# Joint norms with the first batch's tiles normalised on ScalarE and the second batch's on VectorE

## The diff under test

In a norm of two parts ScalarE writes the eight normalised tiles of the first batch, and VectorE those of the second. For an RMS norm ScalarE computes `Copy(x * rstd)` and starts each half when GpSimd has its rstd. For a layer norm it computes `Identity(x * rstd + nmr)`, where nmr = -mean * rstd is one new VectorE instruction of 128x8, placed after the third group of statistics, and ScalarE waits for it before its first tile. TensorE waits for the first batch's tiles on a semaphore of their own, still before the second batch's; the residual add of the first batch waits on it as well. ScalarE's evictions stand behind its eight tiles. The norms of one part are as before.

```diff
+        nmr = sb("nmr", [P, NT])
...
+            split = len(parts) > 1
...
                     for k, part in enumerate(parts):
                         if part.dst is not None:
+                            ready = ntok_first if split and k == 0 else ntok_in
                             for t in range(NT):
-                                pe.wait_ge(ntok_in.sem, ntok_in.take())
+                                pe.wait_ge(ready.sem, ready.take())
                                 tr = nc.tensor.transpose(bank_tiles(4 * k + 2, t), NTOKk[k][:, t, :],
...
                         for h in range(NH):
                             statistics(k, part, range(4 * h, 4 * h + 4))
+                            if split and not rms and (k, h) == (1, 0):
+                                dve.wait_ge(rstd_first.sem, rstd_first.take(NH))
+                                nc.vector.scalar_tensor_tensor(nmr[:, :], mvk[0][:, :, 0], -1.0, rstdk[0][:, :],
+                                                               ALU.mult, ALU.mult).then_inc(shift_first.sem, 1)
                     for k, part in enumerate(parts):
-                        for h in range(NH):
-                            normalise(k, part, range(4 * h, 4 * h + 4))
+                        if not split or k > 0:
+                            for h in range(NH):
+                                normalise(k, part, range(4 * h, 4 * h + 4))
                     for k, part in enumerate(parts):
                         if part.residual is not None:
-                            dve.wait_ge(res_in.sem, res_in.take(NT))
+                            ready = ntok_first if split and k == 0 else res_in
+                            dve.wait_ge(ready.sem, ready.take(NT))
                             nc.vector.tensor_tensor(part.residual, part.residual, NTOKk[k][:, :, :], ALU.add)
...
                 def _(pool):
                     for k in range(len(parts)):
+                        done = rstd_first if split and k == 0 else rstd_in
...
                 def _(act):
+                    if split:
+                        for t in range(NT):
+                            if rms:
+                                if t % 4 == 0:
+                                    act.wait_ge(rstd_first.sem, rstd_first.take())
+                                nc.scalar.activation(NTOKk[0][:, t, :], parts[0].source(0, t), ACT.Copy,
+                                                     scale=rstdk[0][:, t:t + 1]).then_inc(ntok_first.sem, 1)
+                            else:
+                                if t == 0:
+                                    act.wait_ge(shift_first.sem, shift_first.take())
+                                nc.scalar.activation(NTOKk[0][:, t, :], parts[0].source(0, t), ACT.Identity,
+                                                     scale=rstdk[0][:, t:t + 1], bias=nmr[:, t:t + 1])\
+                                    .then_inc(ntok_first.sem, 1)
```

More of the change, by code:

```diff
@@ L197, in mixed_layers_kernel @@
         res_in = flow("normalised_tile_for_residual")
+        rstd_first = flow("rstd_of_first_part_ready")
+        shift_first = flow("shift_of_first_part_ready")
+        ntok_first = flow("normalised_tile_of_first_part_ready")
         class Part:
@@ L230, in _ @@
                     ntok_in.settle(pe)
+                    if split and parts[0].dst is not None:
+                        ntok_first.settle(pe)
                 @block.vector
@@ L280, in _ @@
                         f.settle(dve)
+                    if split and not rms:
+                        rstd_first.settle(dve)
+                    if split and parts[0].residual is not None:
+                        ntok_first.settle(dve)
                 @block.gpsimd
@@ L288, in _ @@
                             nc.gpsimd.tensor_tensor(rstdk[k][:, cols], vek[k][:, cols], minus_half[:, 0:4],
-                                                    ALU.pow).then_inc(rstd_in.sem, 1)
+                                                    ALU.pow).then_inc(done.sem, 1)
                     var_in.settle(pool)
@@ L293, in _ @@
                 def _(act):
+                    if split:
[11 more added lines that the diff above has]
+                                    .then_inc(ntok_first.sem, 1)
+                        (rstd_first if rms else shift_first).settle(act)
                     for k, part in enumerate(parts):
```

## The computation

```python
def _layernorm(x, axis=-1, eps=1e-05):
    m = jnp.mean(x, axis=axis, keepdims=True)
    v = jnp.var(x, axis=axis, keepdims=True)
    return (x - m) / jnp.sqrt(v + eps)

def rmsnorm(x, w):                      # twice inside the first block, EPS = 1e-6
    rms = jax.lax.rsqrt(jnp.mean(x * x, axis=-1, keepdims=True) + EPS)
    return x * rms * w

x = x + _layernorm(_L0_attn_ref(_layernorm(x), ...))   # stage A: gates, linear scan, gated FFN
x = x + _layernorm(_L0_ffn_ref(_layernorm(x), ...))    # stage B: six layers of local attention and FFN
x = x + _layernorm(_L1_attn_ref(_layernorm(x), ...))   # stage C: linear attention
x = x + _layernorm(_L1_ffn_ref(_layernorm(x), ...))    # stage D: experts chosen by top-k
```

## The kernel as it stood

| what | before |
|---|---|
| time, median of three | 2158.33 us |
| profiled execution: its own time, its span | 2162.26 us, 2160.5 us |
| mean granted TensorE clock in it | 0.947 of full speed |
| PE, DVE, ACT, POOL busy | 1924.8, 1724.4, 1402.2, 1245.5 us |
| 10 to 126 us (stage A and its norms): PE, DVE, ACT busy | 70.50, 82.06, 28.83 us |
| 126 to 1790 us (the layers of stage B): PE, DVE, ACT busy | 1639.25, 1395.79, 1286.91 us |

### Its profile

How to read it: one execution, slowest core, us unless ns; L and a number is a source line. 1 busy time by engine, 2 the same in 40 slices (tenths; PEclk the granted TensorE clock), 3 DMA queues, 4 the chain that set the end, 5 groups by cost and what they waited for, 6 DMA issues and landing times. The chain is left out here.

```text
span 2160.5 us, 79755 instructions
## 1 busy us (share of the span) xinstructions
PE 1924.8 (89%) x33532; PEld 1456.8 (67%) x33532; DVE 1724.4 (80%) x3945; ACT 1402.2 (65%) x5039; POOL 1245.5 (58%) x871
## 2 busy tenths in 40 slices
PE   4769999999999999999999999999999984572677
PEld 2348778687786876868868688686886852341455
DVE  5689889698796987969979699697996946887644
ACT  3159779597795976959869589596895942220222
POOL 2258768387683885848858488585783821120000
PEclk8879999999999999999999999999999997695799
DMA  3011112021120211202112021121210100001000
GB/s 112 0 43 43 29 52 56 21 78 31 48 57 22 76 36 44 58 22 76 39 38 58 25 75 41 36 58 28 68 43 16 44 16 13 1 3 58 0 0 20
DMA packets 88160, 85.63 MB, mean 40 GB/s; under 512 B 15360, under 2 KB 82944, under 8 KB 87168
## 3 DMA queue, kind: packets, MB, share of 16 engines
q1 hardware_dynamic: 87808, 80.62, 13.4%
HBM read 25.51 MB, written 1.05 MB: 12 GB/s over the span
## 5 line engine op out<-in xcount | busy, mean ns | idle before, releaser
L1050 POOL TENSOR_TENSOR RN<-N,minus_half 128x8 f32<-128x8 f32 x384 | 632.7, 1648 | 169.2 <-DVE N L978 169.2
L888 ACT ACTIVATE PB<-PS,NMX 128x64 f32<-128x64 f32 x1536 | 470.9, 336 | 30.3 <-DVE NMX L998 30.2
L647 PE MATMUL PS<-WQ,XS 128*128 128x256 f32 x1536 | 434.6, 406 | 7.6 <-SPq L591 6.0
L888 ACT ACTIVATION_READ_ACCUMULATOR PB<-PS,NMX 128x1 f32 x1536 | 347.4, 226 | 0.0
L647 PEld LDWEIGHTS PS<-WQ,XS 128*128 128x128 f32 x1536 | 261.3, 190 | 44.6 <-SPq L591 6.2
L1045 POOL TENSOR_TENSOR RR<-R 128x512 f32<-128x512 f32 x192 | 244.6, 1274 | 79.3 <-DVE QK L1008 79.3
L871 ACT ACTIVATE QKT<-PS 128x512 f32<-128x512 f32 x384 | 229.2, 597 | 86.4 <-PE PS L733 86.4
L1045 POOL TENSOR_TENSOR RR<-R1B,R2B 128x512 f32<-128x512 f32 x192 | 244.7, 1275 | 69.4 <-DVE QK L1008 69.4
L1008 DVE SCALAR_TENSOR_TENSOR QK<-RN,RR 128x512 f32<-128x512 f32 x384 | 261.9, 682 | 0.6 <-POOL RR L1045 0.6
L978 DVE TENSOR_REDUCE N<-SQ 128x8 f32<-128x512 f32 x384 | 259.9, 677 | 0.0
L854 ACT ACTIVATE SQ<-PS 128x512 f32<-128x512 f32 x384 | 236.4, 616 | 8.0 <-PE PS L647 7.7
(11 more groups left out here) (249 smaller groups left out, 3527.5 us busy)
## 6 DMA issues: line engine op xcount, KB each, us to landing
VS<-XB SPq DMA_DIRECT2D x384, 96.0 KB, 2.1
VS<-XB SPq DMA_DIRECT2D x288, 32.0 KB, 1.9
WQ<-in_wqkv SPq DMA_DIRECT2D x40, 192.0 KB, 2.6
WO<-in_wo SPq DMA_DIRECT2D x6, 512.0 KB, 4.2
XS<-XT SPq DMA_DIRECT2D x10, 256.0 KB, 3.3
XS<-XT SPq DMA_DIRECT2D x10, 255.8 KB, 4.2
BIG<-in_wgu SPq DMA_DIRECT2D x1, 2048.0 KB, 8.1
W<-in_w SPq DMA_DIRECT2D x6, 341.0 KB, 3.2
```

The costliest lines, as they stand in the source:

```text
L647: mm = nc.tensor.matmul(PQ[:, m % 2, j * 256:(j + 1) * 256], XSb[b][:, t0:t0 + P], WQ[:, pair * 384:pair * 384 + 256], start=True, stop=True)
L888: ex = nc.scalar.activation(PB[:, g % 2, u, :], SC[:, h, DH * t:DH * t + DH], ACT.Exp, bias=NMX[:, u:u + 1], accum_out=PSUMS[:, g % 2, u:u ...
L1050: nc.gpsimd.tensor_tensor(RN[:, g % 2, :], N2[:, g % 2, :], minus_half[:, :], ALU.pow)
```

## Expected

VectorE's row was taken to bound joint norms, with ScalarE limiting the four transposing layer norms after the change. Gains of 7.3 (residual), 4.1 (RMS) and 2.4 us (layer) make 13.8: 2158.3 - 13.8 = 2144.5 us, between 2140 and 2150.

## Timing with the edit

About level: a run takes 0.44% less time than it did.

| what | before | after |
|---|---|---|
| time, median | 2160.67 us (eight runs, 2157.21 to 2163.1) | 2150.59 us (eight runs, 2148.48 to 2154.16) |
| ratio, 95% interval | | 0.9956 (0.9946 to 0.9966) |
| profiled execution: its own time, its span | 2162.26 us, 2160.5 us | 2148.48 us, 2146.6 us |

The kernel is 10 us faster by the medians and 9.5 us by the ratio (7.3 to 11.7 us by its interval). The prediction had said 2144.5 us, 2140 to 2150. The profiled execution after is one of the fastest of its eight and that of before is slower than its median, so the 13.9 us between the two spans are not the gain.

The account below looks back on a forecast made before the run.

Parts of the forecast that it names:

- the main mechanism: In joint norms, eight of 16 tiles move from VectorE's row to idle ScalarE, which can begin during VectorE's statistics.
- Together 13.8 us, all on the path: All nine joint norms: gains sum to 13.8 us, all counting in the time because a barrier closes every norm.
- Residual norms: Three norms ending in the residual add: ScalarE finishes with VectorE or before; gain 2.4 us each, 7.3 in all.
- ScalarE's row, forecast at 3.1 us: Eight tiles with both operands on ScalarE: 3.1 us, begun about a microsecond before VectorE's own eight.
- RMS norms: Two norms: VectorE's row falls from 4.22 to 2.1 us, last eviction following; gain 2.0 us each, 4.1 in all.
- Layer norms that transpose back: Four norms: ScalarE becomes the limit, 3.1 us of tiles then four evictions of 0.60 us; gain 2.4 us in all.
- The rival named in the prediction: Stage B's layers shift phase and lose the norms' 0.8%, about 2158 us; chances 0.03 the same, 0.02 slower.
- ScalarE loaded no table for the new instructions: ScalarE in the norms: no table load for the change, as stage B's Identity already runs without its own load.

## Looking back

### Why the prediction was wrong by a little

The prediction put the gain at 13.8 us and the time at 2144.5 us, 2140 to 2150. The kernel went from 2160.67 to 2150.59 us, a gain of 10.1 us. The direction held, and so did the main mechanism; the sum did not.

The main cause of the outcome: in a joint norm VectorE normalised 16 tiles in one row behind its statistics, and ScalarE now does eight of them beside it. In a residual norm VectorE's row fell from 5.19 to 2.64 us and the norm from 13.23 to 10.76 us. The nine norms fell from 106.6 to 94.2 us. With the split in the three residual norms alone the kernel was 7.6 us faster, and with it in the six transposing norms alone 5.8 us.

The step that failed is the last sum, "Together 13.8 us, all on the path". It failed in two places: the norms were to give 13.8 us and gave 12.4, above all because the term for the four layer norms was twice too large; and of these 12.4 us the time shows 10, where the prediction took the stages between the norms as fixed. Point by point:

- Residual norms (half of VectorE's row gone, ScalarE hidden), forecast 7.3 us: measured 7.9 in the trace. ScalarE's row, forecast at 3.1 us, took 2.90 us and ended 0.9 us ahead of VectorE. Part of the 7.9 is TensorE's clock: one of the three norms before took 13.68 us, with its first 16 transposes at the lower clock (3.65 us), the other two 13.23 and 13.24. Without that the term is 7.4; the other 0.5 us is luck.
- RMS norms, forecast 2.0 us each: 1.4 for the first and 1.9 for the second. VectorE's eight tiles took 2.33 us, not 2.1, since the second four wait for GpSimd's last reciprocal root, which starts 0.16 us behind VectorE's first tile and takes 1.01 us. The 1.4 is the norm whose first 16 transposes ran at the lower clock after the change, 3.65 us against 1.94; where they ran at the full clock (in three other variants of the changed kernel) it took 10.3 to 10.5 us, which is 1.9 to 2.0 less than before.
- Layer norms that transpose back, forecast 2.4 us in all: 1.2. This is the worst-sized term. ScalarE as the limit and its row of 3.1 us were right (3.19). What was missing is TensorE behind ScalarE: the second batch's eight transposes only start when the first batch's last tile is there, and at the lower clock four take 0.86 us, so the last two evictions start 0.86 us apart and each waits 0.26 us for TensorE. The prediction took them as back to back.
- The stages between the norms, change forecast as nothing: 2.3 us less gain than the norms' spans. Over all runs on record the kernel before averages 2160.5 us (43 runs) and the change 2150.1 us (13 runs); the spread of these runs gives, as an estimate, a gain of 10.3 us with 1.3 us to either side, so 12.4 lies outside, by less than 1 us. A stage's length is not fixed: it depends on how long TensorE stays at the lower clock, and this shifts with the activity inside the norms. The clearest proof is the changed kernel with extra transposes of the identity in its six transposing norms: it took 2140.8 us, and the gates, the FFN, stage C and stage D together were 9.3 us shorter at the same number of instructions.
- Starting from 2158.33, the median of three runs, cost another 2.3 us: eight runs gave 2160.67. From that base the same forecast would have read 2146.9 us.

The miss of 6.1 us is thus 2.3 (base) + 1.4 (norm terms) + 2.3 (stages between the norms). The last part is a remainder, medians less spans, and no trace shows it whole: outside the nine norms the profiled executions took 2053.9 us before and 2052.4 and 2053.2 after, and their own times lie 1.6 us above, 2.1 below and at the median of their kernel. Stages C and D together were 0.6 and 0.8 us longer in the two traces of the change; the FFN of stage A was 0.9 longer in one and 0.6 shorter in the other; stage B took between 1664.1 and 1667.0 us in all eight profiled executions, in no order that follows the change. The two halves of the change, each alone, add up to 13.4 us, as much as their norms are shorter (13.0), so the loss shows only with both; as each half has an interval of 2 to 3 us to either side, this is a hint and no more.

Its cause stays open. With the four layer norms put back to VectorE the kernel took 2151.5 us against its own 2161.4 before, a gain of 9.9 us that cannot be told from that of the whole change; stage D was then 2.1 us shorter (202.3 against 204.4) and stage C 1.3 us longer (110.5 against 109.2). The clock at which stage C starts does not follow the layer norm ahead of it: its first four matmuls took 1.95 us before and 3.75 us after the change, but also 3.75 us in the two kernels in which that norm was left as before and the residual norms were changed, and 1.95 us where it was changed and the residual norms were not. Whether the residual norms cause this was not tested.

The rival named in the prediction, that stage B falls into another phase and loses what the norms gain, did not occur: 1664.1 to 1667.0 us in all eight. ScalarE loaded no table for the new instructions, as forecast: 35 loads in the trace before and 35 after.

### What to carry to other kernels

Moving half of a row of equal tiles to an idle engine brings half the row only where nothing else of that engine follows (here 2.5 us a norm); where the helper also has to evict the results, count its whole queue and the engine behind it, and little is left (0.3 us a norm). Sum such gains stretch by stretch, but give the stretches between them a margin of their own when TensorE works in short bursts: here it was about 2 us against a gain of 12. And take the base from more than a few runs when the change is small: the median of three lay 2.3 us under that of eight, a fifth of the gain.

### What the runs showed of the hardware

- TensorE's granted clock behind a norm depends on transposes that do no useful work. The RMS norm ahead of the FFN of stage A got one idle transpose beside each of its 16 tiles (the norms that read x from SBUF got 16 more ahead of the first tile); the FFN fell from 36.96 to 34.08 us and its granted clock rose from 0.92 to 1.00.
- The same extras in the unchanged kernel were worth nothing (ratio 1.0004): they shortened gates and FFN by 1.9 and 2.0 us and lengthened the six transposing norms by 6.8 us, because two transposes at the lower clock (0.43 us) do not keep up with a tile every 0.26 us.
- VectorE was not slowed by ScalarE reading other PSUM banks beside it: its eight tiles from PSUM took 2.64 us while ScalarE worked on its own for 1.7 us of them, and 2.63 us in the last norm of stage D, which is of one batch and leaves ScalarE idle.
